# Four graph layers on one core: relation matrices in four parts with products of 512 columns, another order in the second gap, and a last norm shared by two engines

## The chip, the core and the metric

The kernel runs on one core of a Trainium2 chip. The core has five engines that run side by side: TensorE (PE, products and transposes; its weight loads are PEld), VectorE (DVE), ScalarE (ACT), GpSimd (POOL) and SyncE (SP), which here only issues transfers. Sixteen DMA engines move data between HBM and the on-chip memory. The metric is the device time of one execution in microseconds.

## The reference, cut to what matters

There are 6250 nodes of 256 values and 106,250 edges, sorted by their target. Four layers run, each followed by a layer norm over the node's 256 values:

```
x = norm(x + gat(x, src, dst, W, att_src, att_dst, bias))        # layer 0
x = norm(x + gin(x, ...))                                        # layer 1
x = norm(x + gat2(relu(gat1(x))))                                # layer 2
x = norm(x + rel(x, weight, edge_weight1, src, dst, edge_type))  # layer 3

def rel(h, weight, norm, src, dst, rel_type):
    transformed = jnp.einsum('ni,rio->rno', h, weight)           # 16 relations, 256 x 256 each
    msg = transformed[rel_type, src] * norm
    return jax.ops.segment_sum(msg, dst, num_segments=h.shape[0])
```

An attention layer `gat` projects each node (x @ W), scores each edge, takes a softmax over the edges of a target, sums the weighted rows of the sources, and adds a bias.

## The kernel before

The nodes lie in 49 blocks of 128 (`BLOCKS`), the blocks in 7 groups of 7 (`GROUP`, `GROUPS`). `g.X` holds all node values, `g.sums` the sums of a layer. The stages run one after another with a barrier between them. Three attention aggregations and two plain ones walk over all edges and take most of the time; the change leaves them alone. It touches three of the stages between them.

The **second gap**, `finish_second` (L1550), ends the first attention of layer 2 and projects for the second. VectorE works out weights (`Attended.weights`), then for each group scales the nodes' own rows (L1410), adds the sums (L1437), divides (L1438) and adds the next layer's bias to `g.X` (L1615). The own rows of a group come by `at.load` (L1380) into one of two buffers, freed by the scaling of the group two before. `Projection.prepare` (L676 to L694) builds the projection's weight columns from `W` and two attention vectors that are spread over all partitions; before, it runs on VectorE behind the average of group 0. TensorE's queue for block n is: turn it over (L636), then multiply block n-2 (L645); the first turn-over of a group waits for its average. ScalarE copies what was turned over, adding bias and ReLU (L660), and empties the products (L670, L673), but starts only when the preparation is done. SP issues own rows, weights, and per group a store of 938 KB (L623) that waits for the group's last block; the next load of own rows stands behind it.

The **third gap**, `finish_third` (L1687) with `Transform`, ends the second attention of layer 2, takes its norm, and multiplies each block with the 16 relation matrices (4 MB in all). Its groups are (0,2), (2,7) and then sevens, the `cuts`. VectorE averages and norms a group: statistics, a root on ScalarE (`ln.root`, L560), factors and `apply_on_vector` (L582). TensorE turns a block over (L1657), ScalarE copies it (L1675), and TensorE multiplies it: eight pairs of relations a block, each pair into one of four PSUM banks. ScalarE empties a pair (L1682, 512 columns) and SP stores each half of a block, 1024 KB (L1652). ScalarE takes its work in order: ahead of block 0's pairs stand the root of group (2,7) and the copy of block 1.

The **last norm**, `last_norm` (L1931): for each of seven groups VectorE takes statistics (L550, L553, L555), ScalarE the root (L560), VectorE the factors (L565, L566), ScalarE applies them block by block (L574), and SP stores the group. GpSimd has nothing to do there.

A product of fp32 operands is two records of the trace, each with its own LDWEIGHTS; a turn-over by TensorE is one.

## Time and profile before

| | us |
|---|---|
| median of 3 runs | 6759.3 (6758.34 to 6760.99) |
| the profiled execution | 6757.26 |
| its span, from the first to the last instruction | 6755.3 |
| TensorE busy | 4672.7 |
| VectorE busy | 4344.5 |
| GpSimd busy | 4081.2 |
| ScalarE busy | 3145.7 |
| second gap, from its first transfer to its last score | 3773.8 to 3851.3 |
| third gap, from its first transfer to its last product | 4980.7 to 5688.5 |
| last norm, from its first statistics to the end | 6716.7 to 6755.3 |

The times of the trace are counted from the span's start. A row of the timeline gives start, duration, engine and line; the brackets at its end tell how long the engine sat idle before it and what ended the wait.

### The profile page before, as it was taken

The numbers are of one execution on the slowest core, as the hardware profiler recorded it, in microseconds if no ns is written. First come the engines' busy times: TensorE is split into PE (matmuls) and PEld (weight loads), VectorE is DVE, ScalarE is ACT, GpSimd is POOL, SyncE is SP. The second block draws the span as 40 slices with busy tenths as digits, with TensorE's granted clock in tenths as the row PEclk, the third lists the DMA queues.
The fourth block names the chain that finished last, engine by engine and source line by source line (L and its number), as shares of the span: only waits on it lengthen the run. The fifth ranks groups of instructions, "written<-read, shape, count | busy, mean of one in ns | idle before, by whom it ended". The sixth has DMA issues, their size and how long they took to land. (4 is left out here: it accounts for less than half of the span.)

```text
span 6755.3 us, 118462 instructions
## 1 busy us (share of the span) xinstructions
PE 4672.7 (69%) x16981; PEld 3303.3 (49%) x16981; DVE 4344.5 (64%) x15040; ACT 3145.7 (47%) x12064; POOL 4081.2 (60%) x4282
## 2 busy tenths in 40 slices
PE   5777777555555565777777677777779998555554
PEld 4444444343444344444445444444458886344343
DVE  4888888855555565878787778778861101555555
ACT  3777777510000025888888577777753332000001
POOL 2777777447777732777777277777720002777775
PEclk8777777778787877777777777777789999877877
DMA  5555555333333322545545454544544444333334
GB/s 163 158 164 164 163 162 163 114 92 112 111 111 112 111 60 78 140 140 140 140 140 141 134 140 140 140 140 140 140 142 162 162 151 137 111 112 111 111 112 121
DMA packets 459674, 891.97 MB, mean 132 GB/s; under 512 B 96849, under 2 KB 292381, under 8 KB 459069
## 3 DMA queue, kind: packets, MB, share of 16 engines
q0 software_dynamic: 204336, 574.37, 30.7%
q1 hardware_dynamic: 239121, 300.19, 13.7%
q10 hardware_dynamic: 15628, 11.14, 0.6%
q8 instruction: 177, 2.90, 0.2%
q14 instruction: 412, 3.38, 0.2%
HBM read 710.63 MB, written 168.96 MB: 130 GB/s over the span
## 5 line engine op out<-in xcount | busy, mean ns | idle before, releaser
L867 POOL DMA_INDIRECT sb_a_rows<-gat_rows,sb_src_rows x2623 | 2501.6, 954 | 1214.7 <-issue 1203.7
L984 ACT ACTIVATE sb_a_rows<-sb_a_rows,sb_a_ex 128x65 f32<-128x65 f32 x10548 | 2546.8, 335 | 5.7
L954 PE MATMUL ps_a_psum<-sb_a_rows,sb_a_onehot 128*128 128x268 f32 x5274 | 2001.1, 526 | 402.6 <-DVE sb_a_onehot L996 230.2
L1309 PE MATMUL ps_a_psum<-sb_a_rows,sb_a_onehot 128*128 x3516 | 1172.6, 491 | 884.6 <-ACTq L1294 566.8
L954 PEld LDWEIGHTS ps_a_psum<-sb_a_rows,sb_a_onehot 128*128 128x128 f32 x5274 | 1225.0, 254 | 936.2 <-DVE sb_a_onehot L996 666.7
L1309 PEld LDWEIGHTS ps_a_psum<-sb_a_rows,sb_a_onehot 128*128 128x128 f32 x3516 | 810.5, 243 | 1246.7 <-issue 1113.9
L1253 POOL DMA_INDIRECT sb_a_rows<-relation_rows,sb_tile_rows x810 | 767.4, 947 | 991.1 <-POOLq L2050 744.0
L1015 DVE TENSOR_TENSOR sb_sums<-sb_sums,ps_a_psum 128x268 f32 x2460 | 1052.7, 428 | 35.7 <-PE ps_a_psum L954 20.6
L1253 POOL DMA_INDIRECT sb_a_rows<-node_rows,sb_tile_rows x810 | 772.8, 954 | 309.0 <-issue 280.7
L996 DVE TENSOR_SCALAR sb_a_onehot<-sb_iota_f,sb_place 128x128 f32<-128x128 f32 x2637 | 808.4, 307 | 48.0 <-issue 46.1
L1667 PE MATMUL ps_rel_py<-sb_rel_w,sb_rel_xt 128*128 128x256 f32 x3136 | 686.3, 380 | 2.7 <-ACT sb_rel_out L1682 2.7
L927 PE MATMUL ps_a_pnode<-sb_scores,sb_a_turned 128*128 x2655 | 350.9, 193 | 440.0 <-issue 382.5
L1667 PEld LDWEIGHTS ps_rel_py<-sb_rel_w,sb_rel_xt 128*128 128x128 f32 x3136 | 593.0, 190 | 81.9 <-ACT sb_rel_out L1682 3.1
L1323 DVE TENSOR_SCALAR sb_a_onehot<-sb_iota_f,sb_place,sb_edge_w 128x128 f32<-128x128 f32 x879 | 329.5, 375 | 376.6 <-POOLq L1246 198.9
L927 PEld LDWEIGHTS ps_a_pnode<-sb_scores,sb_a_turned 128*128 128x128 bf16 x2655 | 266.1, 101 | 598.1 <-issue 531.1
L1337 DVE TENSOR_TENSOR sb_sums<-sb_sums,ps_a_psum 128x256 f32 x879 | 370.4, 421 | 272.6 <-PE ps_a_psum L1309 261.2
L1337 DVE TENSOR_TENSOR sb_x<-sb_x,ps_a_psum 128x256 f32 x879 | 370.2, 421 | 249.8 <-PE ps_a_psum L1309 243.5
L1842 ACT ACTIVATE sb_mlp_ht<-ps_mlp_pt 128x256 f32<-128x256 f32 x49 | 18.2, 385 | 1056.1 <-DMA sb_mlp_vec<-L_gnn_beta 1040.9
L560 ACT ACTIVATE sb_end_std<-sb_end_std 128x7 f32<-128x7 f32 x7 | 1.4, 197 | 1033.7 <-DVE sb_end_std L555 1033.7
L1682 ACT ACTIVATE sb_rel_out<-ps_rel_py 128x512 f32<-128x512 f32 x392 | 233.7, 597 | 434.7 <-PE ps_rel_py L1667 434.7
L979 ACT ACTIVATE sb_a_ex<-sb_a_alpha 128x124 f32<-128x124 f32 x177 | 54.3, 307 | 776.8 <-DVE sb_a_alpha L1127 776.8
L1319 DVE TENSOR_SCALAR sb_a_onehot<-sb_iota_f,sb_place 128x128 f32<-128x128 f32 x879 | 266.9, 304 | 183.3 <-issue 104.8
(206 smaller groups left out, 3410.8 us busy)
## 6 DMA issues: line engine op xcount, KB each, us to landing
relation_rows<-sb_rel_out SPq DMA_DIRECT2D x98, 1024.0 KB
sb_a_turned<-edge_to_node SPq DMA_DIRECT2D x118, 480.0 KB
sb_a_rows<-gat_rows,sb_src_rows POOLq DMA_INDIRECT x2623
sb_a_sp_held<-gat_rows SPq DMA_DIRECT2D x1792, 1.0 KB
sb_a_places<-places_in_block SPq DMA_DIRECT2D x59, 480.0 KB
edge_to_node<-sb_a_turned SPq DMA_DIRECT2D x59, 480.0 KB
sb_a_sp_held<-node_rows SPq DMA_DIRECT2D x1664, 1.0 KB
sb_a_sp_held<-relation_rows SPq DMA_DIRECT2D x1664, 1.0 KB
```

The costliest lines, as they stand in the source:

```text
L867: pool.indirect_dma_start(out=G[:, q % SLOTS, k, :], out_offset=None, in_=g.table, in_offset=bass.IndirectOffsetOnAxis(ap=g.rows[:, q * K ...
L927: last = nc.tensor.matmul(p_node[:, k * 6 * HEADS:(k + 1) * 6 * HEADS], turned01[:, k * P:(k + 1) * P], g.scores[:, bass.ds(blk[k], 1), :, ...
L954: nc.tensor.matmul(p_sum[:, k % OHS, 0:ROW], onehot[:, k % OHS, :], G[:, b, k, :], start=True, stop=True).then_inc(summed, 1)
L984: last = act.activation(part, part, ACT.Copy, scale=ex[:, b, k * HEADS + h:k * HEADS + h + 1])
L996: dve.tensor_scalar(onehot[:, k % OHS, :], g.iota_f[:, :], g.place[:, bass.ds(s, 1)], None, ALU.is_equal)\
L1015: dve.tensor_tensor(acc, acc, p_sum[:, k % OHS, 0:ROW], ALU.add)\
L1253: pool.indirect_dma_start(out=G[:, t % HOLD, :], out_offset=None, in_=table, in_offset=bass.IndirectOffsetOnAxis(ap=rows[:, t:t + 1], axis ...
L1309: nc.tensor.matmul(p_sum[:, k % OHS, 0:DIM], onehot[:, k % OHS, :], flat(G[:, bass.ds(slot[k], 1), :]), start=True, stop=True).then_inc(su ...
L1319: dve.tensor_scalar(onehot[:, k % OHS, :], g.iota_f[:, :], g.place[:, bass.ds(s, 1)], None, ALU.is_equal)\
L1323: dve.tensor_scalar(onehot[:, k % OHS, :], g.iota_f[:, :], g.place[:, bass.ds(s, 1)], weights[:, bass.ds(s, 1)], ALU.is_equal, ALU.mult).t ...
L1337: dve.tensor_tensor(acc, acc, p_sum[:, k % OHS, 0:DIM], ALU.add)\
L1667: last = self.nc.tensor.matmul(self.p_y[:, n % self.BANKS, r * DIM:(r + 1) * DIM], self.xT[:, j % 2, f * P:(f + 1) * P], self.w3[:, f, n * ...
```

## The change

In the second gap the groups are cut as in the third, (0,2), (2,7), sevens. SP issues the projection's weights first, then own rows of two groups, then the two biases. VectorE prepares the weights ahead of all averages, and adds the bias of the first two groups in one operation behind the second average. TensorE's queue keeps its form, so the turn-over of block 2 now has a wait of its own, for group (2,7).

In the third gap the matrices come in four parts of four relations, each in two transfers with a semaphore of its own for the part, behind the own rows of both first groups. TensorE multiplies two relations at once, 512 columns. The turn-over and copy of the next block stand in the middle of a block's eight pairs, no longer in front of them. ScalarE's root for a group stands one block later, behind the pairs of the group's predecessor's first block.

In the last norm ScalarE applies the first four blocks of a group and GpSimd the other three; SP waits for both.

```diff
@@ finish_second
-        cuts = [(c * GROUP, (c + 1) * GROUP) for c in range(GROUPS)]
+        cuts = [(0, 2), (2, GROUP)] + [(c * GROUP, (c + 1) * GROUP) for c in range(1, GROUPS)]
+        opens = {a: n for n, (a, _) in enumerate(cuts)}
             def _(sp):
+                pr.load_weights(sp)
                 at.load(sp, 0)
-                pr.load_weights(sp)
+                at.load(sp, 1)
...
-                at.load(sp, 1)
                 sp.dma_start(next_sb[:, :], next_bias.partition_broadcast(P)).then_inc(next_in, 16)
                 for c in range(GROUPS):
-                    if c + 2 < GROUPS:
-                        at.load(sp, c + 2)
+                    for n in ((2, 3) if c == 0 else (c + 3,)):
+                        if n < len(cuts):
+                            at.load(sp, n)
                     pr.store(sp, c)
             def _(pe):
                 for n in range(BLOCKS + 2):
                     if n < BLOCKS:
-                        c, k = divmod(n, GROUP)
-                        if k == 0:
+                        if n in opens:
+                            c = opens[n]
                             pe.wait_ge(averaged, c + 1)
-                        pr.turn(pe, n, at.T[:, c % 2, k, :])
+                        pr.turn(pe, n, at.T[:, c % 2, n - cuts[c][0], :])
             def _(dve):
                 at.weights(dve, w)
+                pr.prepare(dve)
                 for c, (a, z) in enumerate(cuts):
                     if c >= 2:
-                        dve.wait_ge(pr.turned, (c - 1) * GROUP)
+                        dve.wait_ge(pr.turned, cuts[c - 2][1])
                     at.scale_on_vector(dve, c)
                     at.average(dve, w, c).then_inc(averaged, 1)
-                    if c == 0:
-                        pr.prepare(dve)
-                        dve.wait_ge(next_in, 16)
-                    dve.tensor_tensor(...).then_inc(biased, 1)
+                    if c:
+                        a = 0 if c == 1 else a
+                        if c == 1:
+                            dve.wait_ge(next_in, 16)
+                        dve.tensor_tensor(...).then_inc(biased, 1)
@@ Transform
+    PARTS = 4
+    EACH = FULL // PARTS
     def load_weights(self, sp):
-        for i in range(2):
-            sp.dma_start(self.w3[:, i, :, :],
-                         self.weight[:, i * P:(i + 1) * P, :].rearrange("r p d -> p r d"))\
-                .then_inc(self.loaded, 16)
+        for part in range(self.PARTS):
+            rels = slice(part * self.EACH * self.PAIR, (part + 1) * self.EACH * self.PAIR)
+            for i in range(2):
+                sp.dma_start(self.w3[:, i, rels, :],
+                             self.weight[rels, i * P:(i + 1) * P, :].rearrange("r p d -> p r d"))\
+                    .then_inc(self.loaded[part], 16)
-    def multiply(self, pe, j):
+    def multiply(self, pe, j, opens, done):
         for n in range(self.FULL):
+            if n == self.FULL // 2 and j + 1 < BLOCKS:
+                if j + 1 in opens:
+                    pe.wait_ge(done, opens[j + 1] + 1)
+                self.turn_over(pe, j + 1)
+            if j == 0 and n % self.EACH == 0:
+                pe.wait_ge(self.loaded[n // self.EACH], 32)
             if j * self.FULL + n >= self.BANKS:
                 pe.wait_ge(self.read, j * self.FULL + n + 1 - self.BANKS)
-            for r in range(self.PAIR):
-                for f in range(2):
-                    last = self.nc.tensor.matmul(
-                        self.p_y[:, n % self.BANKS, r * DIM:(r + 1) * DIM],
-                        self.xT[:, j % 2, f * P:(f + 1) * P],
-                        self.w3[:, f, n * self.PAIR + r, :], start=(f == 0), stop=(f == 1))
+            for f in range(2):
+                last = self.nc.tensor.matmul(
+                    self.p_y[:, n % self.BANKS, :], self.xT[:, j % 2, f * P:(f + 1) * P],
+                    self.w3[:, f, n * self.PAIR:(n + 1) * self.PAIR, :]
+                    .rearrange("p r d -> p (r d)"), start=(f == 0), stop=(f == 1))
             last.then_inc(self.mult, 1)
     def evacuate(self, act, j):
         for n in range(self.FULL):
+            if n == self.FULL // 2 and j + 1 < BLOCKS:
+                self.copy_turned(act, j + 1)
@@ finish_third
             def _(act):
                 for j in range(BLOCKS):
-                    if j in opens and opens[j] + 1 < len(cuts):
-                        n = opens[j] + 1
+                    if j - 1 in opens and opens[j - 1] + 1 < len(cuts):
+                        n = opens[j - 1] + 1
                         ln.root(act, n, *cuts[n])
-                    if j + 1 < BLOCKS:
-                        tr.copy_turned(act, j + 1)
                     tr.evacuate(act, j)
@@ last_norm
+        ACTS = 4
             def _(sp):
                     sp.wait_ge(ln.applied, c + 1)
+                    sp.wait_ge(by_pool, c + 1)
+            def _(pool):
+                for c, (a, z) in enumerate(cuts):
+                    pool.wait_ge(ln.coef_ok, c + 1)
+                    for b in range(a + ACTS, z):
+                        last = pool.tensor_scalar(x(b), x(b), ln.inv[:, b:b + 1],
+                                                  ln.shift[:, b:b + 1], ALU.mult, ALU.add)
+                    last.then_inc(by_pool, 1)
             def _(act):
-                        ln.apply(act, c - 1, *cuts[c - 1], x)
+                        a, z = cuts[c - 1]
+                        ln.apply(act, c - 1, a, a + ACTS, x)
```

SP's queue at the start of the third gap, before and after (`sb_rel_w` are the matrices, `sb_f_own_rows` the own rows):

```order
 L1380 DMA sb_f_own_rows<-gat_rows 128x2x268
-L1642 DMA sb_rel_w<-L_gnn_weight 128x16x256 x2
 L1380 DMA sb_f_own_rows<-gat_rows 128x5x268
-L1708 DMA sb_tile_rows<-relation_tile_rows 128x831
+L1650 DMA sb_rel_w<-L_gnn_weight 128x4x256 x8
+L1723 DMA sb_tile_rows<-relation_tile_rows 128x831
```

The two large transfers in front of the five blocks' own rows have become eight small ones behind them.

ScalarE's queue at the same place, first as it was (`sb_f_std` is a root, `sb_rel_xt` the copy of a turned block, `sb_rel_out` pairs emptied):

```order
L560 ACTIVATE sb_f_std<-sb_f_std 128x2
L1675 ACTIVATE sb_rel_xt<-ps_rel_pt 128x256
L560 ACTIVATE sb_f_std<-sb_f_std 128x5
L1675 ACTIVATE sb_rel_xt<-ps_rel_pt 128x256
L1682 ACTIVATE sb_rel_out<-ps_rel_py 128x512 x8
```

and as it is after the change:

```order
L560 ACTIVATE sb_f_std<-sb_f_std 128x2
L1688 ACTIVATE sb_rel_xt<-ps_rel_pt 128x256
L1697 ACTIVATE sb_rel_out<-ps_rel_py 128x512 x4
L1688 ACTIVATE sb_rel_xt<-ps_rel_pt 128x256
L1697 ACTIVATE sb_rel_out<-ps_rel_py 128x512 x4
L560 ACTIVATE sb_f_std<-sb_f_std 128x5
```

The root of group (2,7) has moved behind all eight pairs of block 0, and the copy of block 1 between them.

TensorE's queue there (`ps_rel_pt` turn-overs, `ps_rel_py` products), before:

```order
L1657 MATMUL ps_rel_pt<-sb_ident,sb_x 128x128 x4
L1667 MATMUL ps_rel_py<-sb_rel_w,sb_rel_xt 128x256 x32
L1657 MATMUL ps_rel_pt<-sb_ident,sb_x 128x128 x2
L1667 MATMUL ps_rel_py<-sb_rel_w,sb_rel_xt 128x256 x32
```

and after:

```order
L1665 MATMUL ps_rel_pt<-sb_ident,sb_x 128x128 x2
L1680 MATMUL ps_rel_py<-sb_rel_w,sb_rel_xt 128x512 x8
L1665 MATMUL ps_rel_pt<-sb_ident,sb_x 128x128 x2
L1680 MATMUL ps_rel_py<-sb_rel_w,sb_rel_xt 128x512 x16
```

Half as many products, and block 1 is turned over in the middle of block 0.

## Rows read from the trace of the kernel before

**Rows 1.** The page: its first line, and from part 5 the third gap's products.

```profile
span 6755.3 us, 118462 instructions
...
L1667 PE MATMUL ps_rel_py<-sb_rel_w,sb_rel_xt 128*128 128x256 f32 x3136 | 686.3, 380 | 2.7 <-ACT sb_rel_out L1682 2.7
```

**Rows 2.** Busy time by stretch in the steady third gap; the header names the columns.

```profile
core 0: us, PE busy (x) PEld busy (x) DVE busy (x) ACT busy (x) POOL busy (x), PEclk, DMA share, GB/s
5050.00:5100.00 50.00, 50.00 (x237) 43.92 (x237) 0.33 (x5) 18.28 (x34) 0.00 (x0) 1.00 0.44 147
```

**Rows 3.** Timeline there: start us, us, engine, line, op, out<-in, count [idle before <-releaser].

```profile
5301.14 0.60 ACT L1682 ACTIVATE sb_rel_out<-ps_rel_py 128x512 f32<-128x512 f32 x1 [1.13 <-PE ps_rel_py L1667]
...
5309.77 0.60 ACT L1682 ACTIVATE sb_rel_out<-ps_rel_py 128x512 f32<-128x512 f32 x1 [1.13 <-PE ps_rel_py L1667]
...
5311.78 0.60 ACT L1682 ACTIVATE sb_rel_out<-ps_rel_py 128x512 f32<-128x512 f32 x1 [1.14 <-PE ps_rel_py L1667]
```

**Rows 4.** Timeline of the third gap's start.

```profile
4989.63 0.69 PE L1657 MATMUL ps_rel_pt<-sb_ident,sb_x 128*128 128x128 f32 x2 [10.93 <-DVE sb_x L582]
...
4990.36 0.38 ACT L1675 ACTIVATE sb_rel_xt<-ps_rel_pt 128x256 f32<-128x256 f32 x1 [1.95 <-PE ps_rel_pt L1657]
...
4996.34 0.69 PE L1657 MATMUL ps_rel_pt<-sb_ident,sb_x 128*128 128x128 f32 x2 [6.02 <-DMA sb_rel_w<-L_gnn_weight]
...
4996.82 8.32 PE L1667 MATMUL ps_rel_py<-sb_rel_w,sb_rel_xt 128*128 128x256 f32 x32
...
4998.27 1.49 DVE L1410 TENSOR_TENSOR sb_f_t<-sb_f_own_rows,sb_f_self_w 128x1280 f32<-128x1280 f32 x1 [8.70 <-DMA sb_f_own_rows<-gat_rows]
...
5007.85 7.17 PE L1667 MATMUL ps_rel_py<-sb_rel_w,sb_rel_xt 128*128 128x256 f32 x32 [2.70 <-ACT sb_rel_out L1682]
...
5015.07 13.98 PE L1667 MATMUL ps_rel_py<-sb_rel_w,sb_rel_xt 128*128 128x256 f32 x64
```

**Rows 5.** Timeline of the first stage, TensorE: products of 512, 373 and 264 columns.

```profile
18.88 3.29 PE L352 MATMUL ps_p_pt<-sb_w_ind,sb_w_ones 48*128 48x512 f32 x4
...
37.00 2.10 PE L645 MATMUL ps_p_py<-sb_p_wx,sb_p_yt 128*128 128x264 f32 x4 [5.19 <-ACT sb_p_yt L657]
```

**Rows 6.** Timeline of the second gap: SP's queue, then VectorE, then TensorE.

```profile
3775.39 0.56 SPq L619 DMA_DIRECT2D sb_p_att<-L_gnn_att_dst  x1
...
3778.88 2.03 DVE L1410 TENSOR_TENSOR sb_f_t<-sb_f_own_rows,sb_f_self_w 128x1792 f32<-128x1792 f32 x1 [1.71 <-DMA sb_f_own_rows<-gat_rows]
...
3789.22 2.03 DVE L1615 TENSOR_TENSOR sb_x<-sb_x,sb_f_next_bias 128x1792 f32<-128x1792 f32 x1
...
3808.22 2.02 DVE L1410 TENSOR_TENSOR sb_f_t<-sb_f_own_rows,sb_f_self_w 128x1792 f32<-128x1792 f32 x1 [0.99 <-DMA sb_f_own_rows<-gat_rows]
...
3789.99 2.10 PE L645 MATMUL ps_p_py<-sb_p_wx,sb_p_yt 128*128 128x264 f32 x4 [3.37 <-ACT sb_p_yt L660]
```

**Rows 7.** Transfers by line over the run: count, KB each, us from issue to landing.

```profile
sb_p_att<-L_gnn_att_dst SPq DMA_DIRECT2D x2, 128.0 KB, 4.9
```

**Rows 8.** Timeline of the first gap's start: GpSimd beside VectorE.

```profile
1287.18 4.91 DVE L1437 TENSOR_TENSOR sb_f_t<-sb_f_t,sb_sums 128x1792 f32<-128x1792 f32 x1 [5.31 <-POOL sb_f_t L1416]
...
1296.25 2.39 DVE L550 BATCH_NORM_STATS2 sb_f_stats<-sb_x 128x6 f32<-128x256 f32 x7
1296.29 3.21 POOL L1416 TENSOR_TENSOR sb_f_t<-sb_f_own_rows,sb_f_self_w 128x1792 f32<-128x1792 f32 x1 [6.08 <-DVE sb_x L1541]
```

**Rows 9.** Timeline of the last norm.

```profile
6723.31 3.55 ACT L574 ACTIVATE sb_x<-sb_x,sb_end_shift,sb_end_inv 128x256 f32<-128x256 f32 x7
...
6740.19 0.17 DVE L566 SCALAR_TENSOR_TENSOR sb_end_shift<-sb_end_mv,sb_end_inv 128x7 f32<-128x7 f32 x1
...
6741.02 6.97 ACT L574 ACTIVATE sb_x<-sb_x,sb_end_shift,sb_end_inv 128x256 f32<-128x256 f32 x14
...
6748.43 0.40 SPq L1951 DMA_DIRECT2D out<-sb_x  x1
```

**Rows 10.** Busy time in a stretch of the last norm's stores; columns as in rows 2.

```profile
6742.00:6744.50 2.50, 0.00 (x0) 0.00 (x0) 0.00 (x0) 2.50 (x7) 0.00 (x0) 0.50 1.03 347
```

More of the change, by code:

```diff
@@ L1634, in __init__ @@
         self.p_y = sb.ps("rel_py", [P, self.BANKS, self.PAIR * DIM])
-        self.loaded = sem("rel_loaded")
+        self.loaded = [sem(f"rel_loaded{i}") for i in range(self.PARTS)]
         self.turned, self.copied, self.mult = sem("rel_turned"), sem("rel_copied"), sem("rel_mult")
@@ L1705, in _ @@
                 at.load(sp, 0)
+                at.load(sp, 1)
                 tr.load_weights(sp)
-                at.load(sp, 1)
                 sp.dma_start(g.tile_rows[:, :], g.rel_rows[:, :]).then_inc(rel_rows_in, 16)
@@ L1720, in _ @@
                 tr.turn_over(pe, 0)
-                pe.wait_ge(tr.loaded, 32)
                 for j in range(BLOCKS):
                     pe.wait_ge(tr.copied, j + 1)
-                    if j + 1 < BLOCKS:
-                        if j + 1 in opens:
-                            pe.wait_ge(done, opens[j + 1] + 1)
-                        tr.turn_over(pe, j + 1)
-                    tr.multiply(pe, j)
+                    tr.multiply(pe, j, opens, done)
             @block.scalar
@@ L1734, in _ @@
                 for j in range(BLOCKS):
-                    if j in opens and opens[j] + 1 < len(cuts):
-                        n = opens[j] + 1
+                    if j - 1 in opens and opens[j - 1] + 1 < len(cuts):
+                        n = opens[j - 1] + 1
                         ln.root(act, n, *cuts[n])
-                    if j + 1 < BLOCKS:
-                        tr.copy_turned(act, j + 1)
                     tr.evacuate(act, j)
@@ L1934, in last_norm @@
     with Memory(nc) as sb:
-        own, stored = sem("end_own"), sem("end_stored")
+        own, stored, by_pool = sem("end_own"), sem("end_stored"), sem("end_by_pool")
+        ACTS = 4
         ln = Norm(nc, sem, sb, "end")
@@ L1952, in _ @@
                 sp.wait_ge(stored, 16 * (GROUPS + 1))
+            @block.gpsimd
+            def _(pool):
[5 more added lines that the diff above has]
+                    last.then_inc(by_pool, 1)
             @block.scalar
```

6 lines of the change are left out of this document (3 added, 3 removed).

## The prediction, made before the changed kernel was run

> **What bounds the kernel now.** I read the span and the largest groups on the page first, then for each of the three places that the change touches the busy time by stretch and the timeline around its start and end. The profiled execution took 6757.3 us with a span of 6755.3 us [rows 1]; the median of the timed runs is 6759.3 us, 2.0 us more, so savings are worked out on the profile and taken off both.
>
> *Third gap, steady part.* TensorE is busy 50.00 us of 50.00 at granted clock 1.00, its 2.4 GHz level, with ScalarE at 18.3 us and the DMA engines at a share of 0.44 [rows 2]. ScalarE's idle time ahead of each evacuation is ended by TensorE [rows 3]. Nothing but TensorE counts there: 3136 records, two for each fp32 product [rows 1].
>
> *Third gap, start.* Block 0 is turned over at 4989.63 and its copy ends at 4990.74, but TensorE sits idle until the relation matrices are in: the next turn-over comes at 4996.34, the first product at 4996.82. Block 0 ends in a stall of 2.70 us, since ScalarE stands in front of its evacuations waiting for the norm of group 1, whose own rows came in only at 4998.27. Block 1's products begin at 5015.07 [rows 4].
>
> *Second gap.* VectorE leads: it waits for own rows until 3778.88, averages seven blocks, prepares the weights, and ScalarE and TensorE start at 3789.99. Later VectorE waits 0.99 us for own rows again [rows 6], which SP issues behind a store.
>
> *Last norm.* ScalarE applies 14 blocks in 6.97 us without a gap, 0.49 us each [rows 9], and ends at 6747.99; the span ends 7.3 us later, with the last stores.
>
> **Part 1: the third gap's start.** SP now issues 2 and 5 blocks' own rows, then the matrices in eight pieces of 512 KB. Block 0 needs only the first of four parts. The last 5 blocks' rows (686 kB) landed 1.93 us after the matrices did at the latest [rows 4], 355 GB/s. All bytes ahead of 4998.27 are the same in the new order, so counting back 3.15 MB of the later three parts, part 0 lands at 4998.3 - 8.9 = 4989.4, the others at 4992.4, 4995.3 and 4998.3. TensorE can start when block 0's copy is done, 4990.85, and wants parts 1 to 3 after 3.5 us or more each, so it waits for none. Start earlier by 4996.82 - 4990.85 = 5.97 us. The stall of 2.70 us goes too: ScalarE takes group 1's root only after block 0's eight evacuations. Block 1's turn-over, which stood ahead of block 0's products, now lies between them: 2.01 us instead of 1.73 for an evacuation step that holds a pair [rows 3], less 0.05 won back in the next, 0.23 us lost. Block 0 lost 18.25 - 13.81 - 0.23 - 2.70 = 1.5 us to the 1.2 GHz level; I allow 0.2 us more for a rise that may come later. Sum: 5.97 + 2.70 - 0.23 - 0.2 = **8.2 us**; bounds 7.3 and 8.9.
>
> What is late next: group 1's root now waits for block 0's last evacuation, near 5007.3. VectorE stands behind it with the factors and the apply of five blocks; at ScalarE's 0.49 us a block as a bound that is 2.5 us, with 0.6 for root and factors done by 5010.4. TensorE asks for it at the turn-over of block 2, in the middle of block 1, which begins near 4990.85 + 13.81 + 0.23 + 1.7 = 5006.6: at 5013.5. Cover 3.1 us, so nothing. The later groups have five blocks' time more.
>
> The Trainium skill (DMA: Bandwidth & Descriptors, Bandwidth) says to batch transfers to 1 MiB or more for 75% of peak, which speaks against eight of 512 KB; the rows show 347 GB/s while a 896 KB store moves [rows 10]. It stands as a rival below.
>
> **Part 2: products of 512 columns.** Records fall from 3136 to 1568, LDWEIGHTS with them. Five evacuation steps lie from 5301.14 to 5309.77, 8.63 us for 40 records [rows 3], 215.7 ns each. Two cycles a column at 2.4 GHz make 213.3 ns for 256 columns, so 2.4 ns of a record are not columns. If that is paid per record, 1568 x 2.4 ns = **3.8 us** go. Bounds: 0 if it is proportional to columns, 4.5 if my reading of 8.63 is off by 0.02 us. Weight loads ran inside the products' time already (43.9 us of 50 [rows 2]), so dropping half of them gives nothing. That 512 columns cost no extra: four records with 1770 columns took 3.29 us, four with 1056 took 2.10 us [rows 5], as at 3789.99 [rows 6]; the difference is 1.667 ns a column, exactly two cycles at 1.2 GHz, whose level these durations show.
>
> **Part 3: the second gap.** Weights go first, 2 blocks before 5, and VectorE prepares the weights before it averages. Preparation needs W and two 128 KB vectors spread over all partitions. They are issued 0.45 us earlier than now, the last by 3775.5 [rows 6]. Landing: at best 3777.7 (3778.88 less the 2.7 us in which 938 KB move, from issue, put behind the last issue); at worst 3774.9 + 4.9 [rows 7] = 3779.8. I take 3778.8, the middle, as both rows are equally near. Preparation takes 4.1 us (the average ends near 3785.1, the bias addition behind the preparation starts at 3789.22). Three operations of 1280 columns at 1.49 us [rows 4] and of 2.03 us for 1792 [rows 6] give 4.6 us for group (2,7) and, at 1.05 ns a column, 2.15 for (0,2). Averaged at 3778.8 + 4.1 + 2.15 + 4.6 = 3789.65. TensorE waits for that too, since the turn-over of block 2 stands ahead of the product of block 0 in its queue; products begin at 3790.3 instead of 3789.99. The bias addition for all seven follows, and the next group starts at 3791.6 instead of 3791.17. From there the loads behind the stores set the pace as before (the wait at 3808.22 [rows 6]), moved by the same 0.3 us. SP's load of the next group stands ahead of the first store and waits for work done by 3787, long before that store. So **-0.3 us**, a loss; bounds -1.4 and +0.9.
>
> **Part 4: the last norm.** ScalarE takes 4 of 7 blocks, 4 x 0.49 = 2.0 us a group. VectorE delivers factors every (6740.36 - 6723.28) / 5 = 3.42 us [rows 9] and becomes the pace. Group 5's factors are ready at 6740.36 as now; its four blocks end at 6742.4, those of group 6 at 6744.4. The trace has no GpSimd TENSOR_SCALAR of 256 columns. Bounds: 1792 columns with two inputs took 3.21 us [rows 8], so 256 cost 0.46 plus a start of some 0.1; half of the columns' part is the lower end, 0.3. I take 0.5 us, the end nearest in kind: 1.5 us a group, hidden behind ScalarE up to 0.67 us a block. The stores then bound. Group 4, applied by 6741.02, moves from 6742.0 at 347 GB/s [rows 9, 10]: 1.0 us to start, 2.6 us for 896 KB. Group 5: 6743.4 to 6746.0; group 6 (768 KB, 2.3 us) directly behind it to 6748.3, instead of 6748.0 + 1.0 + 2.3 = 6751.3. The 106-row rest and the end follow unchanged. **3.0 us**, bounds 1.5 and 3.4.
>
> Beside it stands the shared port. VectorE's two-input add took 4.91 us instead of 2.02 while GpSimd multiplied, its statistics (2.39 us for seven beside a GpSimd multiply) nothing more [rows 8]. Of the last norm only the shift factors have two inputs, and only group 6's meets GpSimd; held 1.5 us, it still comes before ScalarE needs it at 6742.4. The Trainium skill (SBUF — State Buffer, two separate sides) calls the pair an exclusive lock that VectorE needs for two inputs or a two-port mode; by that rule, the trace agrees.
>
> **Sum.** 8.2 + 3.8 - 0.3 + 3.0 = 14.7 us. Profiled execution 6757.3 - 14.7 = 6742.6; runs 6759.3 - 14.7 = **6744.6 us**. Adding the parts' spreads as independent, with 1 us for the attention stages that aren't touched, the case's own range is 6742.0 to 6747.5.
>
> **Rivals.**
> - *The 2.4 ns go with the columns.* For it: a record 256 columns long can't tell. Against: two cycles a column came out exact. 6744.6 + 3.8 = 6748.4. Chance 0.13.
> - *Small transfers.* If each 512 KB piece ran alone, with the 1.0 us before it moves [rows 9, 10], a part takes 5.0 us instead of 3.0, the last lands near 5006.5 and TensorE waits some 2.7 us in block 0: 6747.3. Against: pieces queue behind each other. That page's 75% rule would give this direction. Chance 0.06.
> - *GpSimd holds VectorE.* If its port also held statistics, each group grows by 1.5 us, the cadence is 4.9 us and the last factors come at 6752.8: the end 6.9 us later than now rather than 3.0 earlier, 6754.5. Against: rows 8. With GpSimd slower, 1.0 us a block, the gain is 1.5 us: 6746.1. Together 0.06.
> - *Slower than before: 512-column products drag.* Place: all 1568 records. If one costs d ns over two of 256 columns less the 2.4 ns, the gap gives back 1.568 d us; from d = 9.4 ns (2% of 429) the whole gain of 14.7 us is gone, at 12 ns the time is 6763.4. Rows 5 hold d under some 10 ns at the other clock level, not at this one. Chance 0.04.
> - *The pieces don't do what they say*: the order of instructions shows 16 products of 512 columns a block and the new queues, so only the start could fail: if another wait keeps block 0 where it is, 6752.8. Chance 0.07.
>
> **How the numbers follow.** Forecast 0.64. Faster or slower by over 0.2% means 13.5 us, about what a measurement can tell from no change: the line lies at 6745.8, 1.2 us above the forecast, and the forecast's own spread is near that. I let a fifth of its chance cross the line; the rivals nearly all lie above it: faster 0.51, same 0.46, slower 0.03. Range 6741.5 to 6751.0: it takes in the first two rivals and the slow GpSimd, and leaves out a held VectorE, a failed start and dragging products, 0.15, and the forecast's lower tail.
>
> **What would show it.** Right: first 512-column product near 4990.9 and block 1's first near 5006.6; evacuation steps of 1.717 us; second gap's first product at 3790.3; last norm's factors every 3.42 us and GpSimd near 0.5 us a block. Wrong: TensorE idle on a matrix part, a wait for group 1's norm near 5013, a granted clock below 1.00 in the steady part, statistics over 2.4 us for seven beside GpSimd.

## The result, and the profile after

Twelve runs of the changed kernel took 6743.59 to 6756.45 us, median **6748.9**; twelve of the kernel before, beside them, 6756.33 to 6762.88, median 6761.14. The ratio is 0.9983, 95% interval 0.9975 to 0.999: faster by 12.2 us, 0.18%. I had forecast a gain of 14.7 us. The profiled execution took 6746.06 us with a span of 6744.3, against 6757.26 and 6755.3.

The stages, each from its first transfer or instruction to that of the next, in the two profiled executions:

| stage, us | before | after | difference | forecast |
|---|---|---|---|---|
| second gap, to the next attention's first transfer | 81.67 | 83.49 | +1.82 | +0.3 |
| third gap, to the first gather of the relation layer | 714.66 | 703.07 | -11.59 | -12.0 |
| last norm, to the end | 38.62 | 35.82 | -2.80 | -3.0 |
| all other stages together | 5920.3 | 5921.9 | +1.5 | 0 |

The three touched stages gain 12.6 us, close to what the runs show. The 11.0 us between the two spans is that less 1.5 us in stages that the change leaves alone.

The page of the changed kernel: its first line and the rows of the products, of their weight loads and of the evacuations, which answer to rows 1; behind the bar the engine's idle time.

```profile
span 6744.3 us, 115386 instructions
...
L1680 PE MATMUL ps_rel_py<-sb_rel_w,sb_rel_xt 128*128 128x512 f32 x1568 | 683.4, 594 | 0.5 <-ACT sb_rel_xt L1688 0.5
...
L1680 PEld LDWEIGHTS ps_rel_py<-sb_rel_w,sb_rel_xt 128*128 128x128 f32 x1568 | 295.5, 191 | 353.3 <-issue 352.4
L1697 ACT ACTIVATE sb_rel_out<-ps_rel_py 128x512 f32<-128x512 f32 x392 | 234.0, 597 | 438.8 <-PE ps_rel_py L1680 438.8
```

Ahead of its products TensorE was idle for 0.5 us in the whole third gap, where rows 1 had a stall of 2.7, and it waited for no part of the matrices. The steady stretch that answers to rows 2:

```profile
5050.00:5100.00 50.00, 50.00 (x122) 22.36 (x121) 2.44 (x14) 18.02 (x32) 0.00 (x0) 1.00 0.48 156
```

TensorE is as full as before at the same granted clock, with half the records and half the weight loads.

The timeline of the third gap's start, which answers to rows 4; the gap begins at 4983.12 here, at 4980.66 before.

```profile
4983.12 0.92 SPq L1380 DMA_DIRECT2D sb_f_own_rows<-gat_rows  x2
...
4984.09 8.54 SPq L1650 DMA_DIRECT2D sb_rel_w<-L_gnn_weight  x8
...
4991.95 1.48 DVE L1410 TENSOR_TENSOR sb_f_t<-sb_f_own_rows,sb_f_self_w 128x1280 f32<-128x1280 f32 x1
...
4993.26 9.35 PE L1680 MATMUL ps_rel_py<-sb_rel_w,sb_rel_xt 128*128 128x512 f32 x16 [0.47 <-ACT sb_rel_xt L1688]
...
5002.44 0.38 PE L1665 MATMUL ps_rel_pt<-sb_ident,sb_x 128*128 128x128 f32 x2
...
5002.66 13.90 PE L1680 MATMUL ps_rel_py<-sb_rel_w,sb_rel_xt 128*128 128x512 f32 x32
...
5010.23 0.20 ACT L560 ACTIVATE sb_f_std<-sb_f_std 128x5 f32<-128x5 f32 x1
...
5010.88 1.70 DVE L582 TENSOR_SCALAR sb_x<-sb_x,sb_f_inv,sb_f_shift 128x256 f32<-128x256 f32 x5
...
5016.40 0.38 PE L1665 MATMUL ps_rel_pt<-sb_ident,sb_x 128*128 128x128 f32 x2
```

The own rows of blocks 2 to 6 are in when VectorE comes to them at 4991.95. The first product starts 10.14 us after the gap's start, 16.16 before. Block 1's first, four pairs behind 5002.66, comes at 5009.5, 26.4 us after the start, 34.4 before. The norm of group (2,7) is done at 5012.6, 3.8 us ahead of its use at 5016.40.

The second gap, which answers to rows 6; it begins at 3773.90, before at 3773.83.

```profile
3774.87 0.42 SPq L619 DMA_DIRECT2D sb_p_att<-L_gnn_att_dst  x1
...
3775.33 0.95 SPq L1380 DMA_DIRECT2D sb_f_own_rows<-gat_rows  x2
...
3780.63 0.50 DVE L685 COPY sb_p_wx<-sb_p_w 128x256 f32<-128x256 f32 x2 [3.07 <-DMA sb_p_att<-L_gnn_att_dst]
...
3791.32 2.02 DVE L1619 TENSOR_TENSOR sb_x<-sb_x,sb_f_next_bias 128x1792 f32<-128x1792 f32 x1
...
3791.94 1.97 PE L645 MATMUL ps_p_py<-sb_p_wx,sb_p_yt 128*128 128x264 f32 x4
...
3793.26 2.02 DVE L1410 TENSOR_TENSOR sb_f_t<-sb_f_own_rows,sb_f_self_w 128x1792 f32<-128x1792 f32 x1
```

VectorE waits for the weights until 3780.63, not 3778.8. The next group starts at 3793.26, 19.4 us into the gap against 17.3 before. That is 2.0 us later, and the whole gap is longer by nearly as much, 1.8 us.

The last norm, which answers to rows 9; it begins at 6708.44, before at 6716.67.

```profile
6715.09 2.08 ACT L574 ACTIVATE sb_x<-sb_x,sb_end_shift,sb_end_inv 128x256 f32<-128x256 f32 x4
6715.16 1.62 POOL L1969 TENSOR_SCALAR sb_x<-sb_x,sb_end_inv,sb_end_shift 128x256 f32<-128x256 f32 x3 [13.53 <-DVE sb_end_shift L566]
...
6718.38 2.38 DVE L550 BATCH_NORM_STATS2 sb_end_stats<-sb_x 128x6 f32<-128x256 f32 x7
...
6732.16 4.04 ACT L574 ACTIVATE sb_x<-sb_x,sb_end_shift,sb_end_inv 128x256 f32<-128x256 f32 x8
6732.22 3.23 POOL L1969 TENSOR_SCALAR sb_x<-sb_x,sb_end_inv,sb_end_shift 128x256 f32<-128x256 f32 x6 [1.79 <-DVE sb_end_shift L566]
6732.33 0.17 DVE L566 SCALAR_TENSOR_TENSOR sb_end_shift<-sb_end_mv,sb_end_inv 128x7 f32<-128x7 f32 x1
```

The groups follow each other every 3.41 us, GpSimd takes 0.54 us a block, and VectorE's statistics beside it take 2.38 us for seven.

### The profile page after: what moved, and what is told of

Read it like the earlier page. It is cut to its first block and busy times, and to the rows that moved or that the text cites. A ratio compares the mean times of both kernels' runs of the same rounds, so it can differ in the third digit from the quotient of the medians.

```text
span 6744.3 us, 115386 instructions
## 1 busy us (share of the span) xinstructions
PE 4684.8 (69%) x15413; PEld 3010.4 (45%) x15413; DVE 4348.5 (64%) x15043; ACT 3136.4 (47%) x12043; POOL 4090.9 (61%) x4303
## 5 line engine op out<-in xcount | busy, mean ns | idle before, releaser
L1680 PE MATMUL ps_rel_py<-sb_rel_w,sb_rel_xt 128*128 128x512 f32 x1568 | 683.4, 594 | 0.5 <-ACT sb_rel_xt L1688 0.5
L1680 PEld LDWEIGHTS ps_rel_py<-sb_rel_w,sb_rel_xt 128*128 128x128 f32 x1568 | 295.5, 191 | 353.3 <-issue 352.4
```

The costliest lines, as they stand in the source:

```text
L1680: last = self.nc.tensor.matmul(self.p_y[:, n % self.BANKS, :], self.xT[:, j % 2, f * P:(f + 1) * P], self.w3[:, f, n * self.PAIR:(n + 1) * ...
```

## The experiments

The stages of one profile answer more sharply than the times. In four sets of runs, each on one chip, the median of the kernel before was 6761.1, 6768.5, 6764.0 and 6772.8 us, and the untouched stages of the kernels below sum to between 5921 and 5936 us, whatever the edit. So every median stands beside the kernel before on the same chip, and each verdict rests on the stage that the edit touches.

**The whole kernel again.** No edit.

> The changed kernel itself, once more. Its twelve runs lay between 6743.6 and 6756.5 us, the twelve of the kernel before between 6756.3 and 6762.9. Theory: the stages that the change leaves alone differ from run to run by some us (in the two profiled executions they sum to 1.5 us against the changed kernel), so the median comes out within 2 us of 6748.9 and the spread is again over 8 us. Rival: the spread comes from one place of the changed stages, which is then seen as a stage that lasts several us longer in this profile than in the first.

Median 6756.09 beside 6768.48, ratio 0.9981 (0.9972 to 0.999): a gain of 12.4 us again. The spread was 10.2 us. The median itself missed the theory's 2 us by far; the kernel before was slower in this set by as much. The profiled execution was 14.2 us longer than the first, and the extra time lies in many places: 3.0 us in the second gap, 2.0 in the first, 2.8 in the relation layer's aggregation, 1.4 to 1.9 in each of four others. So most of the difference lies outside the change, as the theory has it, but the rival holds for 3.0 us of it: the largest single part is in a changed stage, the second gap.

**The second gap put back.** `finish_second` as before, the rest as changed.

> The changed kernel with the whole second gap put back as it was before the change; all else as changed. In the changed kernel the second gap, from its first transfer to the next attention's first, took 3857.39 - 3773.90 = 83.49 us, before 3855.50 - 3773.83 = 81.67 us, so it lost 1.8 us, not the 0.3 that I forecast. Theory: the whole loss is the late landing of the two spread vectors, and is in this stage alone. Then this stage takes 81.7 us again and the time is 1.8 us under the changed kernel's, about 6747. Rival: the rest of the attention stages changed with the run and not with the edit, and the stage's order costs the 0.3 us of the forecast: then the stage takes 83.2 us or the time is within 0.5 us of the changed kernel's.

The stage took 81.88 us against 83.49, and the median was 6754.83, 1.3 us under that of the changed kernel beside it. The executions of all kernels here whose second gap has the changed order, eight of them, took 83.3 to 87.1 us for it; the two with the order of before took 81.7 and 81.9. The loss is real and lies in this stage. The 1.8 us are its size in the first pair of profiles; in five of the eight it was over 3 us, for the most part by the waits that the third order below shows.

**Products of 256 columns.**

```diff
-            for f in range(2):
-                last = self.nc.tensor.matmul(
-                    self.p_y[:, n % self.BANKS, :], ...
+            for r in range(self.PAIR):
+                for f in range(2):
+                    last = self.nc.tensor.matmul(
+                        self.p_y[:, n % self.BANKS, r * DIM:(r + 1) * DIM], ...
```

> The changed kernel with products of 256 columns again, 64 records a block in place of 32; the order of pairs, turn-overs and parts stays as changed. Theory (2.4 ns of every record are not columns): the third gap's block takes 14.04 us as before instead of 13.96, the gap is 3.8 us longer, the time near 6752.7. Rival: the 0.08 us a block come from the turn-over's new place between the pairs: the block stays at 13.96 us and the time at 6748.9. In neither case does the gap's start move.

Two neighbouring blocks of TensorE's timeline in this kernel, then in the changed one:

```profile
5287.61 0.38 PE L1665 MATMUL ps_rel_pt<-sb_ident,sb_x 128*128 128x128 f32 x2
5287.83 13.98 PE L1681 MATMUL ps_rel_py<-sb_rel_w,sb_rel_xt 128*128 128x256 f32 x64
5301.65 0.38 PE L1665 MATMUL ps_rel_pt<-sb_ident,sb_x 128*128 128x128 f32 x2
```

```profile
5295.48 0.38 PE L1665 MATMUL ps_rel_pt<-sb_ident,sb_x 128*128 128x128 f32 x2
5295.70 13.90 PE L1680 MATMUL ps_rel_py<-sb_rel_w,sb_rel_xt 128*128 128x512 f32 x32
5309.44 0.38 PE L1665 MATMUL ps_rel_pt<-sb_ident,sb_x 128*128 128x128 f32 x2
```

A block takes 14.04 us against 13.96; taken over 44 blocks, from the turn-over 61 us into the gap to the last, 14.034 against 13.954. The kernel before has 14.034 as well. That is 0.080 us for 32 records less, 2.5 ns a record, 3.8 us over 48 blocks. The stage took 707.09 us, 4.2 more than the middle of the others (702.0 to 703.7), the time 4.8 us more. The per-record theory stands; the turn-over's new place does nothing. The edit doubles the products' records and their weight loads together, so the run doesn't tell which of the two the 2.5 ns belong to.

**The last norm put back.** `last_norm` as before.

> The changed kernel with the last norm as before, ScalarE applying all seven blocks of a group. From the first statistics to the end the stage took 6755.3 - 6716.67 = 38.6 us before and 6744.3 - 6708.44 = 35.9 us changed. Theory: the stage takes 38.6 us again, the time is 2.8 us above the changed kernel's, near 6751.7. Rival: part of the 2.8 us comes from the state of the DMA queues that the faster third gap leaves; then the stage takes under 38 us.

The stage took 38.60 us, where all kernels with the shared norm and its groups in this order took 35.8. The median was 6757.68, 1.6 us over the changed kernel's, where 2.8 were expected. The part's worth is 2.8 us by the stage, whatever ran ahead of it.

**Own rows held until the weights are in.**

```diff
                 pr.load_weights(sp)
+                sp.wait_ge(pr.loaded, 48)
                 at.load(sp, 0)
                 at.load(sp, 1)
```

> The changed kernel; in the second gap SP waits until the weights have landed before it issues the own rows of both groups. In the changed kernel VectorE starts on the weights 6.7 us after the gap's first transfer (5.9 to 6.7 in four profiles), where I had forecast 5.0. Theory (sharing): the 938 KB of own rows, issued right behind, take engine time from the two spread vectors. Then the weights are in at 5.3 us or earlier, since the last is issued by 1.4 us and such a vector landed 3.9 us after it elsewhere at best. Rival (own cost): the vectors are slow by themselves, 128 rows of 1 KB from one place of memory; then VectorE starts at 6 us or later as before. In both cases the own rows come in only some 4 us later, near 10 us, about when the preparation ends, so the stage is between 0 and 1.5 us off 83.5 us.

The second gap's start in this kernel; it begins at 3773.31.

```profile
3774.37 0.42 SPq L619 DMA_DIRECT2D sb_p_att<-L_gnn_att_dst  x1
...
3778.05 0.89 SPq L1380 DMA_DIRECT2D sb_f_own_rows<-gat_rows  x2
3778.05 0.49 DVE L685 COPY sb_p_wx<-sb_p_w 128x256 f32<-128x256 f32 x2 [1.08 <-DMA sb_p_att<-L_gnn_att_dst]
...
3782.22 0.69 DVE L1410 TENSOR_TENSOR sb_f_t<-sb_f_own_rows,sb_f_self_w 128x512 f32<-128x512 f32 x1
```

VectorE starts on the last vector 3.7 us after its issue began. With the own rows issued behind it, it started after 5.8 us in the changed kernel's profile and after 4.8 to 5.9 in the seven others with that order. The own rows, issued 3.3 us later than in the changed kernel, still come in before VectorE wants them at 3782.22. The stage took 81.80 us, 1.7 less than 83.49, and the median was 6748.41 beside 6764.02, 15.6 us less. That what is issued behind the vectors delays them is shown; the rival, vectors that are slow by themselves, is excluded. One wait brings back the lost 1.8 us but for 0.1.

**A third order of the second gap.** Own rows of blocks 0 and 1, weights, own rows of 2 to 6; average, preparation, average.

```diff
-                pr.load_weights(sp)
                 at.load(sp, 0)
+                pr.load_weights(sp)
                 at.load(sp, 1)
...
-                pr.prepare(dve)
                 for c, (a, z) in enumerate(cuts):
+                    if c == 1:
+                        pr.prepare(dve)
```

> The changed kernel with a third order in the second gap: SP issues own rows of blocks 0 and 1, then the weights, then own rows of blocks 2 to 6; VectorE averages blocks 0 and 1, then prepares the weights, then averages the rest. Theory (VectorE's queue is the bound and idles only for its first data): the 2.15 us of the first average fit in front of the weights' landing, and the stage is 1.5 to 2.1 us shorter than in the changed kernel, 81.5 to 82.0 us instead of 83.5, and the time 1.8 us under the changed kernel's. Rival: the own rows in front push the weights back by their own time (268 KB, 0.8 us), VectorE waits as long as before, and the stage gains 1.0 us or less.

VectorE starts the first full group 17.35 us into the gap, as wanted, but the stage took 83.89 us. The reason stands later in VectorE's timeline, in four waits for own rows:

```profile
3812.39 2.03 DVE L1410 TENSOR_TENSOR sb_f_t<-sb_f_own_rows,sb_f_self_w 128x1792 f32<-128x1792 f32 x1 [1.25 <-DMA sb_f_own_rows<-gat_rows]
3821.23 2.02 DVE L1410 TENSOR_TENSOR sb_f_t<-sb_f_own_rows,sb_f_self_w 128x1792 f32<-128x1792 f32 x1 [0.76 <-DMA sb_f_own_rows<-gat_rows]
3829.78 2.02 DVE L1410 TENSOR_TENSOR sb_f_t<-sb_f_own_rows,sb_f_self_w 128x1792 f32<-128x1792 f32 x1 [0.47 <-DMA sb_f_own_rows<-gat_rows]
3839.47 2.02 DVE L1410 TENSOR_TENSOR sb_f_t<-sb_f_own_rows,sb_f_self_w 128x1792 f32<-128x1792 f32 x1 [1.61 <-DMA sb_f_own_rows<-gat_rows]
```

They sum to 4.1 us, against 2.3 in the kernel before. Such a sum comes out at either value with the same order: 2.0 and 4.2 us in two executions of the changed kernel, with stages of 83.49 and 86.46 us. So this run is of the kind with longer waits. Its start did what the theory says: beside an execution of the changed kernel with equally long waits (4.2 us, stage 85.49 us, in the table further down) it is 1.6 us shorter. With the shorter waits it would take 81.8 us by my estimate, 83.89 less the 2.1 us between the sums. My 81.5 to 82.0 was missed all the same. The median was 6749.86 beside 6764.02, 14.2 us less.

Over all profiles here the long waits came in five of eight executions with the changed order, in both with this third one, in neither with the order of before and in neither with the hold. With so few, it stays open whether the order makes them more frequent.

**The partial block's group first in the last norm.**

```diff
-        cuts = [(c * GROUP, (c + 1) * GROUP) for c in range(GROUPS)]
+        cuts = [(c * GROUP, (c + 1) * GROUP) for c in (GROUPS - 1, *range(GROUPS - 1))]
...
-                    z = min(z, BLOCKS - 1)
+                    if z == BLOCKS:
+                        z = BLOCKS - 1
+                        sp.dma_start(out[z * P:NODES, :], g.X[0:LAST, z, :]).then_inc(stored, 16)
                     sp.dma_start(out[a * P:z * P, :].rearrange("(b p) d -> p b d", p=P),
                                  g.X[:, a:z, :]).then_inc(stored, 16)
-                sp.dma_start(out[z * P:NODES, :], g.X[0:LAST, z, :]).then_inc(stored, 16)
```

> The changed kernel with the last norm's groups in another order: the group with the partial block first, and its 106 rows stored in front of it, then groups 0 to 5. In the changed kernel the queues are full (337 to 347 GB/s) until 6740.3 us and then move the 106 rows at 43 to 71 GB/s until 6743.0. Theory: this small store costs 2.7 us because it uses few queues and stands alone at the end; moved to the front it is hidden, the last group's 896 KB in place of 768 KB add 0.37 us, and the stage takes 33.6 us instead of 35.9; the time is 2.3 us less. Rival: the last transfer's completion takes those microseconds whatever it is, and the stage takes 36 us.

Busy time by stretch at the end of the changed kernel (the last two columns are the share of the 16 DMA engines and GB/s):

```profile
6736.30:6740.30 4.00, 0.00 (x0) 0.00 (x0) 0.00 (x0) 0.00 (x0) 0.00 (x0) 0.50 1.01 330
6740.30:6743.30 3.00, 0.00 (x0) 0.00 (x0) 0.00 (x0) 0.00 (x0) 0.00 (x0) 0.50 0.12 35
```

and of this kernel, whose span ends at 6745.8:

```profile
6742.80:6743.80 1.00, 0.00 (x0) 0.00 (x0) 0.00 (x0) 0.00 (x0) 0.00 (x0) 0.50 1.04 349
6743.80:6744.80 1.00, 0.00 (x0) 0.00 (x0) 0.00 (x0) 0.00 (x0) 0.00 (x0) 0.50 0.68 225
6744.80:6745.80 1.00, 0.00 (x0) 0.00 (x0) 0.00 (x0) 0.00 (x0) 0.00 (x0) 0.50 0.00 0
```

The tail of 3 us at a share of 0.12 is gone and the stage takes 33.42 us, 2.4 less; the median was 6748.71 beside 6764.02, 15.3 us less. A share of 0.12 is two engines of sixteen. The Trainium skill (DMA: Bandwidth & Descriptors, Why a DMA increments its semaphore by 16 and not by 1) says that a transfer is spread over the largest number of engines up to 16 that divides its slowest dimension; 106 rows give two, and the trace agrees.

**Both edits together.**

> Both of the last two edits together: the third order of the second gap and the last norm with the partial block's group first. If they add up, the second gap takes 81.5 to 82.0 us and the last norm 33.6 us, and the time is 4.1 us under the changed kernel's, some 16.5 us (0.24%) under the kernel before. Rival for the sum: the second gap's wait for own rows behind the stores takes back what its start gains, as the queue of stores sets the pace there; then only the norm's 2.3 us remain.

The norm took 33.41 us, the second gap 84.02, again with long waits (0.90, 1.15 and 2.15 us). Median 6750.05 beside 6764.02, 14.0 us: not the 16.5 expected, and less than the norm's order alone. The norm's part adds up. The gap's gain doesn't show, as the rival says; its profile has the long waits, and whether all its runs had them isn't known.

**The hold and the norm's order together**, beside the changed kernel on the same chip.

> The changed kernel with both edits that shortened a stage: SP holds the own rows of the second gap until the weights have landed, and the last norm takes the partial block's group first. Theory: VectorE starts on the second full group 17.4 us after the gap's first transfer instead of 19.3, so with the same waits for own rows the stage is 1.8 us shorter; the last norm takes 33.4 us instead of 35.8. Sum 4.2 us less than the changed kernel run beside it. Rival: the loads behind the stores, which in three executions cost VectorE 4.2 us of waiting in place of 2.0, fall into step with the earlier start and take back the 1.8 us; then the sum is 2.4 us.

> The changed kernel once more, on the same chip and beside the kernel that should be faster than both. On three chips it, or a kernel within 2 us of it, was 12 to 14 us under the kernel before, by medians; both theories expect 10 to 15 us here, and stages within 0.2 us of 35.8 us for the last norm and within 1 us of 703 us for the third gap.

| | median | below the kernel before | ratio | second gap | last norm |
|---|---|---|---|---|---|
| hold and order | 6756.65 | 16.1 us | 0.9977 (0.9968 to 0.9986) | 81.37 | 33.42 |
| changed kernel | 6760.27 | 12.5 us | 0.998 (0.9971 to 0.9989) | 85.49 | 35.79 |

VectorE starts its first full group after 17.26 us, in the changed kernel after 19.18. Of the 4.1 us between the second gaps 1.9 are that start, the rest the waits (1.9 against 4.2 us). This version is under both kernels in median, 3.6 us under the changed one where 4.2 were expected; the intervals of the two ratios overlap, so that it beats the changed one rests on the stages.

**ScalarE's root in its old place.**

```diff
-                    if j - 1 in opens and opens[j - 1] + 1 < len(cuts):
-                        n = opens[j - 1] + 1
+                    if j in opens and opens[j] + 1 < len(cuts):
+                        n = opens[j] + 1
```

> The changed kernel with ScalarE's root of the next group back in front of a block's pairs, where it stood before the change; own rows, parts and products as changed. Theory (the stall of 2.70 us came from own rows that stood behind 4 MB of matrices): with the own rows in front, group (2,7)'s statistics are done 17.2 us after the gap's first transfer; ScalarE empties its first pair at 17.7 instead of 13.95, and TensorE, which fills four banks until 19.3, never waits: the gap stays at 703 us. Rival (the root's place made the stall): TensorE waits 1 us or more in block 0 and the gap is longer by that.

ScalarE waits for the statistics, then catches up; the gap begins at 4989.10.

```profile
4999.23 9.12 PE L1680 MATMUL ps_rel_py<-sb_rel_w,sb_rel_xt 128*128 128x512 f32 x16 [0.47 <-ACT sb_rel_xt L1688]
...
5006.48 0.21 ACT L560 ACTIVATE sb_f_std<-sb_f_std 128x5 f32<-128x5 f32 x1 [7.30 <-DVE sb_f_std L555]
5006.60 1.55 ACT L1697 ACTIVATE sb_rel_out<-ps_rel_py 128x512 f32<-128x512 f32 x3
...
5008.41 13.90 PE L1680 MATMUL ps_rel_py<-sb_rel_w,sb_rel_xt 128*128 128x512 f32 x32
```

TensorE never waits for ScalarE's emptying, and the gap takes 702.82 us, with 702.0 to 703.7 in the others. With the own rows ahead of the matrices the stall of 2.70 us is gone whether or not the root has moved; the root's new place is worth nothing beside it. The turn-over and copy of block 1 stayed in their new place in this run, so their share isn't tried.

**VectorE's addition beside GpSimd in the last norm.** The edit adds work that no output needs.

```diff
                         ln.factors(dve, w, c - 1, *cuts[c - 1])
+                        k = (2 + (c - 1) % 5) * GROUP
+                        dve.tensor_tensor(g.sums[:, k:k + GROUP, 0:DIM], g.sums[:, 0:GROUP, 0:DIM],
+                                          g.sums[:, GROUP:2 * GROUP, 0:DIM], ALU.add)
```

> The changed kernel with one more operation a group in the last norm: VectorE, behind the factors, adds two stretches of 1792 columns of the sums into a third, whose values nobody uses; it begins together with GpSimd's three applies (one wide input each, 1.63 us). Alone such an add took 2.02 us. Theory A (any GpSimd work holds a two-input operation of VectorE, as a GpSimd multiply of two wide inputs did in the first gap, 4.91 us for 2.02): the add takes 3.6 us. Theory B (the hold needs two wide inputs on GpSimd too): it takes 2.0 to 2.1 us. GpSimd's 0.54 us a block may grow in either. The stage grows by about 7 such adds.

```profile
6749.49 2.02 DVE L1991 TENSOR_TENSOR sb_sums<-sb_sums 128x1792 f32<-128x1792 f32 x1
6749.67 3.34 POOL L1969 TENSOR_SCALAR sb_x<-sb_x,sb_end_inv,sb_end_shift 128x256 f32<-128x256 f32 x3 [2.00 <-DVE sb_end_shift L566]
...
6757.00 0.30 DVE L566 SCALAR_TENSOR_TENSOR sb_end_shift<-sb_end_mv,sb_end_inv 128x7 f32<-128x7 f32 x1
```

The addition started 0.18 us ahead of GpSimd and took its 2.02 us; GpSimd's three blocks took 3.34 us instead of 1.63: the first 2.27, the other two 0.55 each. Each of the seven additions held one apply like this, for 2.26 to 2.39 us, and the stage took 48.7 us. In the first gap GpSimd was ahead; rows 8 have VectorE's addition there, and the changed kernel has both:

```profile
1282.39 6.38 POOL L1416 TENSOR_TENSOR sb_f_t<-sb_f_own_rows,sb_f_self_w 128x1792 f32<-128x1792 f32 x2 [40.60 <-DMA sb_f_own_rows<-gat_rows]
...
1285.74 4.91 DVE L1437 TENSOR_TENSOR sb_f_t<-sb_f_t,sb_sums 128x1792 f32<-128x1792 f32 x1 [5.50 <-POOL sb_f_t L1416]
```

GpSimd's second multiply ends at 1288.77, and the addition, begun at 1285.74, ends 1.9 us after that. So theory A's number fails and B's comes out, but neither theory is tested as it was meant, since each addition started ahead of the apply that it met; only the last one also began while another apply ran, in that one's last 0.07 us. What is shown: a GpSimd operation with one wide input is held by an addition that started before it, and an addition is held by a GpSimd multiply with two wide inputs that started before it. Whether one wide input on GpSimd holds an addition that comes second isn't shown. The Trainium skill (SBUF — State Buffer, two separate sides) gives the rule that the first to start has the pair for the whole instruction, and these two cases agree. A third kind doesn't agree throughout: the shift factors of the last group, small but with two inputs, start 0.11 us behind a GpSimd apply of 0.56 us in the changed kernel and take 0.17 us (the row at 6732.33), as they do alone. In this run the same operation began at 6757.00 in the middle of a GpSimd apply and took 0.30 us, until that apply ended. What makes the difference is open.

## Why the prediction came out as it did

**Part 1, the start: right.** 8.2 us forecast, 26.4 against 34.4 us measured, 8.0. First product forecast 5.97 us earlier, measured 6.02. Block 1's first product forecast near 5006.6 in the time of before, measured 4980.66 + 26.4 = 5007.1. That the sum fits to 0.2 us is in part luck: in the thirteen profiles with the new start this product comes 25.4 to 27.1 us after the gap's start, so one execution can be off by some 1 us either way. The norm of group (2,7) forecast done by 5010.4, measured 5010.1. Only the allowance for the clock was small: 16.27 us lie between the two first products where 13.81 + 0.23 at full clock were expected, so the lower level cost 2.2 us here and not 1.5 + 0.2. Which edit does it is settled for the stall as against the root's place (it is the own rows' place), while the 6 us are read off the timeline, and no run has the parts without the new order or the order without the parts: TensorE starts once block 0's copy is in and waits for no part.

**Part 2, 512 columns: right in mechanism and size.** 3.8 us forecast from 2.4 ns a record; the 256-column version gives 0.080 us a block, 3.8 us. This was the widest bound of the forecast (0 to 4.5) and its first rival; it is settled by one run. Whether the cost lies in the product's record or in its weight load is not. The forecast took rows 5 to be at the 1.2 GHz level by their durations. The granted clock of the profile says so only for the second of these two stretches, each with the same four product records of 264 columns in 2.10 us (the counts below take in two neighbours):

```profile
36.99:39.11 2.12, 2.11 (x6) 1.60 (x7) 0.00 (x0) 0.41 (x2) 1.51 (x3) 1.00 0.89 306
3789.99:3792.10 2.11, 2.11 (x6) 1.59 (x7) 2.11 (x2) 0.89 (x4) 0.00 (x0) 0.50 0.00 0
```

The column ahead of the share, 1.00 and 0.50, and the equal durations don't go together, so the level of rows 5 rests on the durations alone.

**Part 3, the second gap: the step that failed.** The step reads: "I take 3778.8, the middle", for the landing of the weights, with 3779.8 as the worst. It was 3780.63. Neither end has a term for the 938 KB of own rows that are issued right behind the vectors; that delay was put at nothing without a reason. The hold shows what it is worth: from issue to VectorE's start 3.7 us with nothing behind, 5.8 with the own rows behind. The rest of the step's chain was right: from landing to first product 11.3 us, forecast 11.5. The loss was 1.8 us instead of 0.3, outside my bound of 1.4, and it accounts for 1.5 of the 2.5 us by which the forecast gain was too large. A second statement of the step did not hold either: that the loads behind the stores set the pace as before. In five of eight executions with this order they cost VectorE 4.0 to 4.4 us in place of 2.3, and the stage took 85.5 to 87.1 us.

**Part 4, the last norm: right.** 2.8 us for 3.0; GpSimd 0.54 us a block for 0.5, cadence 3.41 us for 3.42, statistics not held. One sentence in it was wrong without effect: group 6's shift factors were to be held up to 1.5 us, and took 0.17 (the row at 6732.33).

**Sum.** 8.2 + 3.8 - 0.3 + 3.0 = 14.7 became 11.6 (start and columns together, 12.0 forecast) - 1.8 + 2.8 = 12.6 by stages, 12.2 by medians. These two agree more closely than they had to, since the profiled execution is one with the short waits in the second gap. The median of 6748.9 lies 4.3 us above 6744.6, inside the range: 2.5 us are the gain, and 1.8 us are that the kernel before itself took 6761.1 in these runs and not 6759.3. The gain is under the line of 13.5 us, to which I had given 0.51; the interval of the ratio lies below 1, so a gain is shown.

**The rivals.** Columns, not records: excluded by the 256-column run. Small transfers: excluded for 512 KB, as the windows of one us from 4986 to 4999 hold 346 to 382 GB/s; smaller pieces weren't tried. GpSimd holding the statistics, dragging products and a failed start: none appeared.

## What to carry to other kernels

A transfer that an engine waits for isn't safe because it was issued first: what is queued behind it can delay it, here by 2 us, and a single wait of the issuing engine gives that back when the later data isn't needed yet. Where TensorE is full, long products save the few ns that each record and its weight load cost together, here 2.5, and that is worth counting records for. Look at the last transfers for a share far under one: here a store of 106 rows alone at the end cost 2.4 us, and it could be put in front.

## What was unexpected of the hardware

The order of arrival at the shared port: VectorE's addition held GpSimd when it was first (2.27 us for an apply of 0.55), and was held by GpSimd's multiply when second (4.91 us for 2.02). Seven columns of shift factors were held in one execution and not in eight others.

Loads of own rows that are queued behind a 938 KB store made VectorE wait 1.7 to 2.5 us in all in some executions of the second gap and 4.0 to 4.4 in others, of the same kernel too. What decides between the two stays open.

The granted clock in block 0. Two stretches of the changed kernel, and one of its second execution, where the first product came at 5004.1:

```profile
4995.30:4997.30 2.00, 2.00 (x4) 0.84 (x3) 1.97 (x2) 0.23 (x1) 0.00 (x0) 0.50 1.10 348
4997.30:4999.30 2.00, 2.00 (x5) 0.80 (x4) 1.97 (x5) 0.46 (x2) 0.00 (x0) 0.89 1.11 352
```

```profile
5008.00:5010.00 2.00, 2.00 (x3) 0.67 (x2) 1.97 (x5) 0.49 (x1) 0.00 (x0) 0.53 1.11 352
```

The rise to 2.4 GHz came some 4.5 us after the first product in the one and 5.8 in the other, with the same work ahead of it. The second turn-over accordingly stood anywhere from 18.3 to 20.0 us after the gap's start in the kernels with the new order. That is a scatter of 1.7 us which no edit here explains.
